# A selective scan with an expert layer: three of four token blocks of two chunks scaled on ScalarE and summed on TensorE

## The diff under test

Blocks 0, 1 and 2 of the first two chunks are scaled by ScalarE and summed by TensorE; block 3 stays on VectorE. The third chunk keeps two blocks for its six states. The third block is scaled into half of `ysb`, which the expert tiles use later. Three y sums hold three of the four ring banks, so that one is left for everything else, and the steps of that work are moved: the transposes of xn start one step earlier, the ranks and cb as well, z two steps later, and the four base tiles stand three steps apart from step 47 on, between the z tiles, where they stood in steps 56 to 59.

```diff
@@ -158,6 +158,8 @@
         act = sb("act", [P, 2, H // P, P])
         ysb = sb("ysb", [P, 2, DM])
+        scaled_to = [xt[:, 0], xt[:, 1], ysb[:, 0]]
+
         bank = [ctx.enter_context(nc.psum_tensor(f"bank{i}", [P, 512], F32)) for i in range(8)]
         da, hT = bank[0:DAR], bank[DAR:DAR + HTR]
         ring = bank[DAR + HTR:] + da + hT
@@ -196,9 +198,9 @@
         EPI_END = dict(ac_st=3, sp_x1=10, gp_r=7, ac_n=7, gp_rms=7, gp_tag=8, pe_x2=8, ac_x2=8, pe_lgT=9,
                        ac_lgT=9, pe_lg=10, dv_route=10, ac_ex=10, pe_rank=11, dv_place=11, dv_table=12, gp_rows=12, per=TB)
-        SP_XIN, AC_ST, GP_R, AC_XN, PE_U, AC_U = 54, 12, 24, 22, 29, 30
-        PE_RK, AC_RK, PE_CB, AC_CB, PE_CT, AC_CT, SP_B = 37, 41, 42, 46, 47, 48, 47
-        PE_Z, AC_Z, GP_DELTA, GP_BASE = 44, 45, 54, 42
+        SP_XIN, AC_ST, GP_R, AC_XN, PE_U, AC_U = 54, 12, 24, 22, 28, 29
+        PE_RK, AC_RK, PE_CB, AC_CB, PE_CT, AC_CT, SP_B = 36, 40, 41, 45, 45, 46, 46
+        PE_Z, AC_Z, GP_DELTA, GP_BASE = 46, 47, 54, 42
         SP_AHEAD = 12
@@ -207,10 +209,10 @@
-        EARLY, PART, HALF, AC_SCALE, PE_SUM, DV_SUM = 2, 6, 2, 5, 7, 3
+        EARLY, PART, AC_SCALE, PE_SUM, DV_SUM = 2, 6, 5, 7, 3
         DV_PART = PART * TB + 6
-        PE_BASED, PE_BASE, AC_BASE = 2, 56, 57
+        PE_BASED, PE_BASE, AC_BASE = 2, 47, 48
         AC_AHEAD = 2
@@ -257,7 +259,11 @@
         def summed(q):
             c, i = divmod(q, UNITS)
-            return i % TB < HALF and i // TB < states(c)
+            return i % TB < blocks(c) and i // TB < states(c)
+
+        def blocks(c):
+
+            return 3 if c < EARLY else 2 if c == EARLY else 0
         def states(c):
@@ -267,8 +273,8 @@
             c, i = divmod(q, UNITS)
             n, t = divmod(i, TB)
-            before = sum(states(d) for d in range(c)) + min(n, states(c)) if c < NC else EARLY * (NS - 1) + PART
-            return HALF * before + (min(t, HALF) if c < NC and n < states(c) else 0)
+            before = sum(blocks(d) * states(d) for d in range(c))
+            return before + min(n, states(c)) * blocks(c) + (min(t, blocks(c)) if n < states(c) else 0)
         def adds(q):
@@ -276,7 +282,7 @@
         def sums(c, n, t):
-            return HALF * (sum(states(d) - 1 for d in range(c)) + n) + t + 1
+            return sum(blocks(d) * (states(d) - 1) for d in range(c)) + n * blocks(c) + t + 1
         per_chunk = sum(room(s) for s in range(UNITS))
@@ -377,8 +383,8 @@
                 for k in range(KB):
                     if s == PE_U + 2 * k:
                         take_turn(st, st - s + AC_U + 2 * k, "u", c, k)
-                if s - PE_BASE in range(TB) and c <= PE_BASED:
-                    take_turn(st, st + AC_BASE - PE_BASE, "base", c, s - PE_BASE)
+                if s in range(PE_BASE, PE_BASE + 3 * TB, 3) and c <= PE_BASED:
+                    take_turn(st, st + AC_BASE - PE_BASE, "base", c, (s - PE_BASE) // 3)
                 for what, first, last in (("rk", PE_RK, AC_RK), ("cb", PE_CB, AC_CB), ("ct", PE_CT, AC_CT)):
                     if s == first:
                         take_turn(st, st - s + last, what, c)
@@ -479,7 +485,7 @@
             def store_x1(c):
                 sp.wait_ge(S["acc_done"], adds((c + 1) * UNITS))
                 if c <= EARLY:
-                    for t in range(HALF):
+                    for t in range(blocks(c)):
                         taken_away(sp, "y", c, t)
                 sp.dma_start(out[c * CH:(c + 1) * CH, :].rearrange("(b p) d -> p b d", p=P), x1[:, c % 2])\
                   .then_inc(S["x1_stored"], 16)
@@ -747,7 +753,7 @@
                     ac.wait_ge(S["rows_out"], rows_sent(c - 1))
                 if i < TB:
                     ac.wait_ge(S["acc_done"], adds((c + 1) * UNITS - TB + i + 1))
-                    if c < EARLY and i < HALF:
+                    if c < EARLY and i < blocks(c):
                         taken_away(ac, "y", c, i)
                     mean(1, c, i, x1[:, c % 2, i], rows[:, i, 0:DM], "mean2_ready")
                 if i > 0:
@@ -822,7 +828,7 @@
                         full(ac, "y", c - 1, t)
                 else:
                     ac.wait_ge(S["sums_done"], sums(c, n - 1, t))
-                nc.scalar.activation(xt[:, t], hT[q % HTR][:], ACT.Copy, scale=ct[:, c % 2, t, n:n + 1]).then_inc(S["scaled"], 1)
+                nc.scalar.activation(scaled_to[t], hT[q % HTR][:], ACT.Copy, scale=ct[:, c % 2, t, n:n + 1]).then_inc(S["scaled"], 1)
             def save_states(m):
                 ac.wait_ge(S["scan_done"], (m + 1) * KB)
@@ -930,8 +936,8 @@
                     for t in range(TB):
                         if s == AC_XN + t // 2:
                             norm_x(c, t)
-                    if s - AC_BASE in range(TB) and c <= PE_BASED:
-                        copy_base(c, s - AC_BASE)
+                    if s in range(AC_BASE, AC_BASE + 3 * TB, 3) and c <= PE_BASED:
+                        copy_base(c, (s - AC_BASE) // 3)
                     if s in range(AC_U, AC_U + 2 * KB, 2):
                         copy_u(c, (s - AC_U) // 2)
                     if s == AC_RK:
@@ -974,7 +980,7 @@
                 m, t = divmod(q, TB)
                 c, n = divmod(m, NS)
                 dv.wait_ge(S["hT_full"], q + 1)
-                if c == EARLY and t < HALF and n == PART + 1:
+                if c == EARLY and t < blocks(c) and n == PART + 1:
                     taken_away(dv, "y", c, t)
                 if n == 0 or summed(q - TB):
                     base_made(dv, c, t)
@@ -1122,13 +1128,13 @@
                     first_drive(st + 2)
                 if DV_LAG <= st < SCAN_STEPS + DV_LAG and not summed(st - DV_LAG):
                     accumulate(st - DV_LAG)
-                if st - EARLY * UNITS - DV_PART in range(HALF):
+                if st - EARLY * UNITS - DV_PART in range(blocks(EARLY)):
                     add_sum(EARLY, st - EARLY * UNITS - DV_PART, PART + 1)
                 if st in gate_at:
                     gate(gate_at[st])
                 c, s, at = epilogue(st)
                 if c is not None:
-                    if s in range(at["ac_st"], at["ac_st"] + HALF) and c < EARLY:
+                    if s in range(at["ac_st"], at["ac_st"] + blocks(c)) and c < EARLY:
                         add_sum(c, s - at["ac_st"], NS)
                     if s == at["dv_route"]:
                         route(c)
@@ -1226,7 +1232,7 @@
                 if n == 0:
                     begin("y", c, t)
                 pe.wait_ge(S["scaled"], scales(q + 1))
-                last = nc.tensor.matmul(ring_bank("y", c, t)[:], ident[:], xt[:, t], start=n == 0, stop=n == states(c) - 1)
+                last = nc.tensor.matmul(ring_bank("y", c, t)[:], ident[:], scaled_to[t], start=n == 0, stop=n == states(c) - 1)
                 if n == states(c) - 1:
                     ended(last, "y", c, t)
                 else:
@@ -1348,8 +1354,8 @@
                         project_cb(c, s - PE_CB)
                     if s == PE_CT:
                         transpose_c(c)
-                    if s - PE_BASE in range(TB) and c <= PE_BASED:
-                        base(c, s - PE_BASE)
+                    if s in range(PE_BASE, PE_BASE + 3 * TB, 3) and c <= PE_BASED:
+                        base(c, (s - PE_BASE) // 3)
                     if s in range(PE_Z, PE_Z + 3 * KB, 3):
                         time_rank(c, (s - PE_Z) // 3)
                 for g, r in pieces_at.get(st, ()):
```

## What the kernel has to compute

```python
def step(h, inp):                       # for each token; h is 512 channels x 16 states
    dA_t, dBu_t, C_t = inp
    h = dA_t * h + dBu_t
    y_t = jnp.einsum('bdn,bn->bd', h, C_t)
    return (h, y_t)
...
y = y + u * D
x = x + y                               # u is layernorm(x)
x = x + experts(layernorm(x))           # gelu(x W_gate) * (x W_up), then W_down, weighted
```

## Baseline

| what | before |
|---|---|
| time, median of 3 runs | 1447.0 us (1445.88 to 1449.44) |
| time of the profiled execution | 1447.75 us |
| its span in the profile | 1446.0 us |
| mean granted TensorE clock | 0.967 of full |
| TensorE (PE) busy | 1302.8 us, 90% |
| VectorE (DVE) busy | 1162.6 us, 80% |
| GpSimd (POOL) busy | 993.8 us, 69% |
| ScalarE (ACT) busy | 933.5 us, 65% |

### Its profile

One profiled execution on the slowest core, in us unless ns is written; L12 is line 12 of the kernel. 1 busy time (PEld: TensorE's weight loads), 2 busy tenths in 40 slices (PEclk: granted clock), 3 DMA queues, 4 the chain that ended last, 5 costly groups with the idle time before them and its releaser, 6 DMA issues.

```text
span 1446.0 us, 25849 instructions
## 1 busy us (share of the span) xinstructions
PE 1302.8 (90%) x8198; PEld 977.6 (68%) x8198; DVE 1162.6 (80%) x1841; ACT 933.5 (65%) x1589; POOL 993.8 (69%) x888
## 2 busy tenths in 40 slices
PE   5688689667999999999999999999979889999996
PEld 2345344435777778777777777678867667888875
DVE  2998898899999998999999999999998444545450
ACT  4778878755796679667967796779556333333332
POOL 4987979877987998799879987998681521111111
PEclk9799899888999999999999999999999989999999
DMA  3112130235796988698869787878896799999995
GB/s 113 45 37 66 45 111 31 84 117 207 231 290 204 313 246 285 214 316 244 282 223 316 243 277 232 301 227 271 294 301 204 265 356 341 355 343 348 343 356 136
DMA packets 153480, 333.05 MB, mean 230 GB/s; under 512 B 32448, under 2 KB 32960, under 8 KB 153344
## 3 DMA queue, kind: packets, MB, share of 16 engines
q1 hardware_dynamic: 137280, 293.31, 58.5%
q0 software_dynamic: 16064, 38.09, 11.4%
HBM read 284.36 MB, written 47.00 MB: 229 GB/s over the span
## 4 chain that ended last, share of the span: by engine, by line
PE 45%; DVE 14%; issue 12%; POOL 12%; ACT 10%; DMA 5%; SPq 2%; DVEq 0%; POOLq 0%; ACTq 0%
PE bank L1286 21%; PE bank L1299 10%; POOL dbu L615 9%; PE bank L1219 6%; DVE h L969 5%; DVE x L985 4%; DMA w_down<-expert_weights 3%; ACT bank L811 2%; PE bank L1248 2%; PE bank L1186 2%; PE bank L1179 1%; PE bank L1208 1%; ACT L860 1%; DMA delta<-expert_weights 1%; ACT rows L835 1%
## 5 line engine op out<-in xcount | busy, mean ns | idle before, releaser
L615 POOL TENSOR_TENSOR dbu<-du,brep 128x512 f32<-128x512 f32 x512 | 671.8, 1500 | 68.3 <-DVE h L969 51.0
L969 DVE TENSOR_TENSOR_SCAN h<-bank,state,dbu 128x512 f32<-128x512 f32 x512 | 648.1, 1275 | 44.1 <-ACT bank L811 43.7
L1286 PEld LDWEIGHTS bank<-xT,w_gu 128*128 128x128 f32 x4544 | 538.6, 193 | 70.1 <-issue 60.2
L1286 PE MATMUL bank<-xT,w_gu 128*128 128x128 f32 x4544 | 558.2, 277 | 15.5 <-ACT u L842 9.0
L811 ACT ACTIVATE bank<-delta,a_neg 128x512 f32<-128x512 f32 x512 | 350.0, 687 | 253.8 <-DVE h L969 252.4
L1219 PEld LDWEIGHTS bank<-ident,h 128*128 128x128 f32 x2048 | 246.5, 146 | 213.1 <-issue 79.1
L1219 PE MATMUL bank<-ident,h 128*128 128x128 f32 x2048 | 324.5, 284 | 72.9 <-DVE x L985 48.0
L985 DVE SCALAR_TENSOR_TENSOR x<-bank,ct,x 128x512 f32<-128x512 f32 x440 | 321.3, 730 | 19.6 <-PE bank L1219 18.1
L644 POOL DMA_INDIRECT out<-ysb,aux x71 | 112.3, 1582 | 251.4 <-ACT ysb L872 201.9
L1299 PE MATMUL bank<-w_down,act 128*128 128x512 f32 x432 | 208.4, 599 | 8.7 <-DMA w_down<-expert_weights 6.5
L1004 DVE STREAM_TRANSPOSE xT<-xt 32x128 f32<-32x128 f32 x416 | 125.8, 302 | 48.3 <-DMA xt<-sorted_rows 43.0
(11 more groups left out here) (149 smaller groups left out, 1033.2 us busy)
## 6 DMA issues: line engine op xcount, KB each, us to landing
w_gu<-expert_weights SPq DMA_DIRECT2D x71, 2048.0 KB, 9.6
w_down<-expert_weights SPq DMA_DIRECT2D x108, 512.0 KB, 8.9
brep<-b_rows SPq DMA_DIRECT2D x127, 256.0 KB, 6.3
xt<-sorted_rows SPq DMA_DIRECT2D x71, 256.0 KB, 6.4
delta<-expert_weights SPq DMA_DIRECT2D x34, 512.0 KB, 9.0
x_in<-x SPq DMA_DIRECT2D x8, 1024.0 KB, 6.3
out<-x SPq DMA_DIRECT2D x8, 1024.0 KB, 12.5
aux<-sorted_rows SPq DMA_DIRECT2D x142, 0.5 KB, 5.8
```

Source lines behind the costliest of these rows:

```text
L615: gp.tensor_tensor(dbu[:, st % BR], du[:, c % 2, k], brep[:, m % BRR], ALU.mult).then_inc(S["dbu_ready"], 1)
L969: V.tensor_tensor_scan(h[:, m % HG, k], da[st % DAR][:], dbu[:, st % BR], state[:, n, k:k + 1], ALU.mult, ALU.add).then_inc(S["scan_done"], 1)
L1286: last = nc.tensor.matmul(ring_bank(what, g)[:, j * P:(j + 1) * P], w_gu[:, g % 2, k, half * H + j * P:half * H + (j + 1) * P], xT[:, g % ...
```

## Measured

Run time went up by 2.5%.

| what | after |
|---|---|
| time, median of 4 runs | 1482.8 us (1480.45 to 1484.97), before 1446.4 beside it |
| ratio after / before | 1.0248, 95% interval 1.0225 to 1.0272 |
| time of the profiled execution | 1480.45 us, span 1478.7 us |
| mean granted TensorE clock | 0.971 |

A forecast was written before the change was run, and what follows sets the result against it. The prediction took VectorE to bound the first two chunks: 13 us gained there, less 10 us for the lone bank, plus 5 us from spreading the bases, made 8 us faster. Predicted 1439 us, range 1426 to 1452.

The forecast's parts named there:

- the third block costs ScalarE time only: First two chunks: ScalarE gets one more 674 ns activation per state, 4.8 us in all, still under VectorE's 5.8 us.
- What the lone bank costs: First two chunks: eight TensorE waits of 1.3 us, plus those of C and normalized-row transposes, delay decays by 10 us.
- VectorE sets the pace in the first two chunks: First two chunks: VectorE bounds the steps, 1.58 us per scan; one multiply-add less gives 0.6 us on some 22 states, 13 us.
- spreading the four base tiles returns 5 us: Old bundle of four bases: copy waited 1.84 us and multiply-add 1.11 us for TensorE; spreading them returns about 5 us.
- the rest passes to the end and nothing else changes: Behind the first two chunks: the 8 us gain passes to the end, as expert work starts by the same steps.
- The other side that the prediction named: Some 14 same-step bank waits stall scale, decay and scan 2 us each: 28 us lost against 18 gained, 1457 us; slower 0.19.

## Review

### Why the prediction was wrong

The prediction said 8 us faster; the kernel became 36 us slower. The spans of the two profiled executions differ by 32.7 us, of which 23.1 are lost in the first two chunks and 10.1 in chunks four to eight. The main cause lies in steps 40 to 64 of the first two chunks, which took 53.9 us each instead of 42.6. Of these 11.3 us, 5.5 are TensorE's waits inside a step for the one free bank, and 5.8 stayed when those waits were gone, with TensorE nearly full (busy 46.97 of 48.40 us) by the sums of the third block. The prediction feared the waits, and it was right in that; it had no term for TensorE's work, none for the chunks behind, and a gain of which little came.

**That the third block costs ScalarE time only: TensorE's own time had no term.** The prediction set VectorE's saved multiply-add against ScalarE's added activation. But TensorE sums the third block, with two more matmuls of 0.59 us for each state, in steps in which it already had the projections. Steps 40 to 64 of the first chunk (length, then busy time of TensorE, its weight loads, VectorE, ScalarE and GpSimd, granted clock, DMA share, GB/s): before; with two blocks and all places moved; the change; the change with z and base four steps apart:

```profile
97.50:140.10 42.60, 39.52 (x186) 22.04 (x184) 36.84 (x38) 34.91 (x66) 36.13 (x30) 1.00 0.08 23
...
96.80:139.20 42.40, 38.72 (x184) 21.88 (x182) 36.94 (x38) 35.17 (x66) 33.81 (x29) 1.00 0.17 57
...
95.20:149.10 53.90, 46.85 (x207) 24.90 (x204) 33.66 (x31) 39.36 (x72) 34.78 (x29) 1.00 0.13 41
...
94.40:142.80 48.40, 46.97 (x211) 25.64 (x210) 33.83 (x32) 39.94 (x75) 33.47 (x28) 1.00 0.06 14
```

TensorE's 39.5 us became 46.9, more than the whole stretch took before. With z and base four steps apart no matmul of either waited for the other, and the stretch still took 48.4 us, 6.0 more than with two blocks. The matmuls that sum the third block, out of `ysb`, are nearly as much, 6.1 us (steps 40 to 64 of the first chunk after the change: operation, count, busy us, mean ns, idle before):

```profile
L1235 PE MATMUL bank<-ysb,ident 128*128 128x512 f32 x12 | 6.1, 594 | 0.0
```

This part is argued from busy times, whose ends are modelled, since no run gave the third block a second bank.

**What the lone bank costs: about 15 us, not 10.** The prediction took eight waits of TensorE for ScalarE's reads of z, with those of C and of the normalized rows, for 10 us. TensorE waited 5.2 us ahead of the four base tiles of the first chunk, 1.3 us each as the prediction had it and 1.9 at the longest. Moving the base tiles by one step with every instruction kept took that to 1.3 us, and the stretch from 53.9 to 50.8 us. With z and base four steps apart the stretch took 48.4 us, and the kernel 1456.2 us against 1472.7 with the spacing of the change (both with chunks four to eight as they were before). So the eight waits cost 11.0 us, 1.4 us each: nearly what TensorE waited, since it had little other idle time (it was busy 46.9 of 53.9 us). The term was short by the transposes of the normalized rows: steps 4 to 28 of the second chunk took 51.1 us instead of 47.1, with one wait of 5.6 us, and 47.1 again with two blocks. Whether those 4.0 us are the bank's or the third block's no run parts.

**That VectorE sets the pace in the first two chunks: wrong for most steps.** The prediction read the rate of 1.58 us a step from one window of 30 us and VectorE's shares of 97% and 92% from two of some 50, and credited 0.6 us for each of 22 states, 13 us. In steps 28 to 40 the 0.6 us came, 18.0 to 16.1 us and 19.9 to 18.1, so 3.7 us in all. In the first chunk TensorE was then busy 15.8 of 16.1 us, so hardly more could have come there. Steps 4 to 16 of the first chunk took 17.7 us instead of 17.3 at a granted clock of 0.72 instead of 0.78: around 48.6 us two sum matmuls took 1.91 us, at 1.2 GHz, and in the kernel with z and base four steps apart 1.02 us, at 2.4 GHz. In both TensorE had waited 10.9 us for a scan, until 41.4 and 41.9 us.

```profile
48.56 1.91 PE L1235 MATMUL bank<-xt,ident 128*128 128x512 f32 x2
...
48.85 1.02 PE L1247 MATMUL bank<-xt,ident 128*128 128x512 f32 x2
```

In four of the kernels with three blocks, at a clock of 0.78 to 0.79, these steps took 16.2 to 16.4 us, so about 1 us of gain can come there. In steps 16 to 28 ScalarE makes the next chunk's statistics and was busy 18.1 of 20 us already before (then 19.3), and nothing came; steps 40 to 64 are TensorE's, as above. The 41.5 and 43.7 us of ScalarE that looked like slack were means over such stretches. The Trainium skill, page "Perfetto Trace Analysis", section "Optimization Strategy", says that a kernel can have several regimes in which the most contended engine differs; the trace agrees: after the change, from 59 to 111 us, first ScalarE (19.3 of 20.0 us) and GpSimd (19.7), then VectorE (16.1 of 16.1), then TensorE (15.2 of 15.7) are near full.

**That spreading the four base tiles returns 5 us: it returned nothing.** With the places moved and two banks left, steps 40 to 64 took 42.4 us against 42.6. The waits of 1.84 and 1.11 us in the old bundle were real, but TensorE was busy 39.5 of these 42.6 us, and the base tiles take its time wherever they stand.

**That the rest passes to the end and nothing else changes: half wrong.** The time lost in the first two chunks passed to the end whole: the third chunk took 137.4 us both times. But the change moves the projections of all eight chunks, and the count of expert pieces in each step is computed from those places, so 337 of 937 pieces moved by a step or two. With both put back for the chunks behind, the kernel took 1472.7 us instead of 1482.8. This is 10 of the 36 us, and the prediction had no term for it, though the diff shows constants that are not limited to the first chunks. Putting back only one of the two left 5.2 us (new places) and 13.1 us (new order) of loss.

The 23.1 us of the first two chunks add up from 11.0 us of waits between z and base and 11.7 us that stayed in steps 40 to 64 without them, 4.0 us around the normalized rows and 0.8 us in the first chunk up to step 28, less 3.7 us of gain and 0.7 us in the first four steps of the second chunk. The other side that the prediction named, 1457 us, had the sign, but by terms that did not hold: 28 us of stalls, where waits cost about 15, against 18 us of gain, of which 4 came.

### What to carry to other kernels

When a change moves work between engines, add up the work of every engine that it touches, stretch by stretch: here the third engine, neither the one relieved nor the one charged, had 46.9 us of work in steps that took 42.6. When it takes a buffer away, go through every step in which its next user needs it while its last reader is in the same step; on an engine that is full otherwise, each such wait is lost whole (5.2 us of waits, 5.5 us of time). A rate from one window is a limit of that window: split the stretch where the side work changes, and credit a saved engine only where it is the full one. And where a schedule is computed from constants, compare the computed schedule, also in the parts of the kernel that the change doesn't mean.

### What was not expected of the hardware

The durations of instructions back to back on VectorE overlap in the profile: three scans of 1.27 us each took 3.62 us in a row (119.13 us, after), so 1.18 us from start to start. That is why four steps with two multiply-adds took 6.0 us in steps 28 to 40 before, where the sum of durations was 6.54, and 5.4 us after, where it was 5.82. The difference of 0.6 to 0.7 us was right, both sums were too high.

```profile
119.13 3.62 DVE L975 TENSOR_TENSOR_SCAN h<-bank,state,dbu 128x512 f32<-128x512 f32 x3
```
